# Cross-attention scores from stacks of key and query halves that pass through DRAM

## The chip, the cores and the metric

The kernel runs on one core of a Trainium2 chip. The metric is device time in microseconds (us) from the first to the last instruction, as the median of three runs. TensorE (PE; its weight loads are PEld) multiplies, VectorE (DVE) and ScalarE (ACT) read its results from PSUM, GpSimd (POOL) has little to do here, and SyncE (SP) issues most DMAs.

## The reference

Two layers, each a cross-attention and a feed-forward block, over `x` of 8 batches x 256 rows x 256 features. The part that the change touches is

```python
x = x + tanh(g_xattn[0]) * L0_xattn(layernorm(x), ctx_1024, ctx_1024, mask_Bx1xS2_bk0, ...)
...
x = x + tanh(g_xattn[1]) * L1_xattn(layernorm(x), ctx_1024, ctx_1024, mask_SxS2_fk0, mask_BxS2_bf0, ...)
```

with, in each, 16 heads of 16 features and 120 keys of a batch:

```python
scores = einsum('bhqd,bhkd->bhqk', Q, K) / 4      # Q: 256 rows, K: 120 rows
scores = where(mask, -inf, scores)                # layer 0; layer 1: NEG where masked, plus an additive 256x120 mask
out = softmax(scores) @ V ... @ Wo + bo
```

The feed-forward blocks (an attention with routed value and output experts, and a mixture of 12 experts) stay as they are.

## The kernel before

Six stages follow each other on all engines: set-up, cross-attention 0, feed-forward 0, cross-attention 1, and the mixture of experts in two parts. Float32 products are made of float16 halves: a tensor is a high and a low half, and a product is high x high + high x low + low x high (`matmul3`, lines 82 to 84).

`xattn_stage` walks over 8 tiles (one per batch) of 8 units. A unit is 128 query rows and 4 heads. In unit u each engine works through a written order with semaphores between the engines:

- PE: transposes of the probabilities of unit u-1 (line 560), product with V of unit u-3 (lines 82 to 84), one step of the next tile's front (below), a part of the last tile's output product (lines 581 to 590), and the scores of unit u+2 (lines 547 and 550, in layer 1 also three products with the additive mask, line 545).
- DVE: maxima of the scores of unit u (line 687), low half of the transposed probabilities of unit u-2 (line 691), the low half of the front step, and parts of the output.
- ACT: high half of the transposed probabilities of unit u-2 (line 481), the high half of the front step, then the exponentials of unit u (line 473).

The front of a tile has five steps through one PSUM bank, each of which goes PE, ACT, DVE before the next may begin: normalised x transposed (XN), context transposed (CTX), queries (Q), keys (K), values (V). It stands in units 0 to 4 of the tile before. Scores of unit u+2 wait on PE for the exponentials of unit u, because there are two score banks.

The scores of 4 heads are one product with the key mask over 480 columns (`mask_w` x `mb`) and, for each of two pairs of heads, three products over 32 rows and 240 columns: the pair's rows of `qt` against `km`, in which `spread_keys` (ACT, line 463) has put the keys of the even heads and zeros, and of the odd heads and zeros, side by side. SP loads the context and mask of a tile two tiles ahead.

Of the kernel before, what the change touches and what calls it, by code (L numbers as in the profile page):

```python
# [25 lines left out]
P = 128  # L26
# [103 lines left out]
def setup_stage(nc, a, s):  # L130

    with ExitStack() as ctx:
# [80 lines left out]
        def _(pool):  # L213
# [41 lines left out]
        def _(dve):  # L255
# [8 lines left out]
            dve.wait_ge(pool_step, 5)  # L264
# [5 lines left out]
            chain(dve.tensor_scalar(s.mask_w[:, 0], s.first[:].to_broadcast([P, P]), MASKED, None, ALU.mult))  # L270
            left = NEG
            for n in range(3):
                limb = bf16_part(left)
                left -= limb
                chain(dve.tensor_scalar(s.limb[:, n:n + 1], s.row_f[:], float(n), limb, ALU.is_equal, ALU.mult))
            chain(dve.tensor_reduce(s.first[:], s.limb[:], AX_X, ALU.add))
            dve.tensor_copy(s.mask_w[:, 1], s.first[:].to_broadcast([P, P]))
# [23 lines left out]
            dve.tensor_reduce(s.odd_of[:], s.head_of[:].rearrange("p (j i) -> p i j", i=2), AX_X, ALU.add)  # L301
# [41 lines left out]
BACK = 2 * TPB  # L343


def xattn_stage(nc, a, s, layer):
# [3 lines left out]
    with ExitStack() as ctx:  # L350
# [11 lines left out]
        km = two("km", [P, 2, C, 2, SK], F16)  # L362
# [24 lines left out]
        km_ready = sem("km_ready")  # L387
# [12 lines left out]
        ones_set = sem("ones_set")  # L400
# [16 lines left out]
        def _(sp):  # L417
            masks = (a["mask_Bx1xS2_bk0"].rearrange("b o k -> b (o k)"), a["mask_BxS2_bf0"])[layer]
            for b in range(B):
                if b >= 2:  # L420
                    sp.wait_ge(load_free, b - 1)
                sp.dma_start(c_in[b % 2][:], a["ctx_1024"][b]).then_inc(loaded[b % 2], 16)
                sp.dma_start(m_in[b % 2][:], masks[b:b + 1, :].partition_broadcast(P)).then_inc(loaded[b % 2], 16)
            if layer == 1:
                sp.wait_ge(ones_set, 6)
                sp.dma_start(s.rows_in[0:1, :], zeros[0:1, :]).then_inc(rows_zeroed, 16)
                sp.wait_ge(rows_zeroed, 16)

        @block.gpsimd
        def _(pool):  # L430
            chain = Chain(pool, ones_set)
# [4 lines left out]
            chain(pool.memset(zeros[:, D:D + 1].bitcast(I32), TOKENS))  # L436

        @block.scalar
        def _(act):
            def evacuate(b, j):  # L440
# [6 lines left out]
                elif j == Q_T:  # L447
                    for to in (qf[par], qt[par][:, 0]):
# [1626 lines left out]
```

## Time and profile before

| | us |
|---|---|
| median of three runs | 1441.53 (1438.38 to 1442.84) |
| span of the profiled execution, its first to last instruction | 1442.0 |
| cross-attention 0, from its first tile's first load to its last unit | about 49 to 246 |
| cross-attention 1 | about 751 to 973 |
| PE, DVE, ACT, POOL busy over the span | 1253.7, 1135.6, 903.7, 278.4 |

The trace gives no other duration of the profiled execution than its span, which is 0.5 us above the median and within the three runs. A busy PE in these views counts a matmul until its modelled end; neighbours overlap, so how long PE is held by a group is read from the start of the group to the start of what follows.

### The profile page before, as it was taken

The numbers are of one execution on the slowest core, as the hardware profiler recorded it, in microseconds if no ns is written. First come the engines' busy times: TensorE is split into PE (matmuls) and PEld (weight loads), VectorE is DVE, ScalarE is ACT, GpSimd is POOL, SyncE is SP. The second block draws the span as 40 slices with busy tenths as digits, with TensorE's granted clock in tenths as the row PEclk, the third lists the DMA queues.
The fourth block names the chain that finished last, engine by engine and source line by source line (L and its number), as shares of the span: only waits on it lengthen the run. The fifth ranks groups of instructions, "written<-read, shape, count | busy, mean of one in ns | idle before, by whom it ended". The sixth has DMA issues, their size and how long they took to land. (4 is left out here: it accounts for less than half of the span.)

```text
span 1442.0 us, 35263 instructions
## 1 busy us (share of the span) xinstructions
PE 1253.7 (87%) x13822; PEld 996.9 (69%) x13822; DVE 1135.6 (79%) x2068; ACT 903.7 (63%) x2071; POOL 278.4 (19%) x242
## 2 busy tenths in 40 slices
PE   1599998589989899889938999994699999999996
PEld 1376666367767767667725676763489999899995
DVE  5578887689999999999643777777688888888884
ACT  1477875158667677667624667663277677677762
POOL 2000000100000000000000000000236666666663
PEclk8689999799999999999666999995599999999998
DMA  8000000133452353352220000000867788778871
GB/s 231 12 9 9 6 2 2 41 93 74 114 146 67 101 151 76 100 151 73 68 66 9 5 9 5 2 2 1 290 225 227 227 249 245 222 231 250 234 189 30
DMA packets 172065, 152.96 MB, mean 106 GB/s; under 512 B 62589, under 2 KB 154386, under 8 KB 171906
## 3 DMA queue, kind: packets, MB, share of 16 engines
q1 hardware_dynamic: 151906, 129.51, 30.0%
q0 software_dynamic: 13936, 16.79, 6.1%
q10 hardware_dynamic: 6064, 4.46, 1.1%
q8 instruction: 110, 1.80, 0.5%
q14 instruction: 49, 0.40, 0.1%
HBM read 116.89 MB, written 36.70 MB: 107 GB/s over the span
## 5 line engine op out<-in xcount | busy, mean ns | idle before, releaser
L1857 POOL DMA_INDIRECT out<-m_yo,m_xg x70 | 161.5, 2307 | 135.9 <-DVE m_yo L1972 120.5
L1879 ACT ACTIVATE m_hf<-m_ps,m_bue 128x256 f32<-128x256 f32 x280 | 117.3, 471 | 106.5 <-PE m_ps L84 106.5
L82 PE MATMUL m_ps<-m_xt,m_us 128*128 128x256 f16 x560 | 153.7, 274 | 0.0
L83 PE MATMUL m_ps<-m_xt,m_us 128*128 128x256 f16 x560 | 153.7, 274 | 0.0
L84 PE MATMUL m_ps<-m_xt,m_us 128*128 128x256 f16 x560 | 153.6, 274 | 0.0
L82 PE MATMUL m_ps<-m_ds,m_hs 128*128 128x256 f16 x560 | 152.6, 273 | 0.3 <-DVE m_yo L1972 0.3
L84 PE MATMUL m_ps<-m_ds,m_hs 128*128 128x256 f16 x560 | 152.6, 273 | 0.0
L83 PE MATMUL m_ps<-m_ds,m_hs 128*128 128x256 f16 x560 | 152.6, 273 | 0.0
L473 ACT ACTIVATE x_pr<-x_ps,x_mx 128x120 f32<-128x120 f32 x512 | 143.3, 375 | 9.8 <-DVE x_mx L687 9.2
L1053 ACT ACTIVATE f_pr<-f_ps,f_nb 128x256 f32<-128x256 f32 x256 | 107.8, 477 | 66.0 <-DVE f_nb L1331 65.7
L481 ACT ACTIVATE x_pt<-x_ps 120x512 f16<-120x512 f32 x128 | 77.0, 602 | 86.2 <-PE x_ps L84 78.8
L691 DVE SCALAR_TENSOR_TENSOR x_pt<-x_ps,x_pt 120x512 f16<-120x512 f32 x128 | 88.2, 689 | 54.2 <-ACT x_pt L481 53.2
L1539 DVE SCALAR_TENSOR_TENSOR m_ds<-m_draw,m_ds 128x2048 f16<-128x2048 f32 x35 | 80.2, 2292 | 42.7 <-ACT m_ds L1527 42.7
L550 PE MATMUL x_ps<-x_km,x_qt 32*128 32x240 f16 x768 | 105.9, 273 | 0.0
L1335 DVE SCALAR_TENSOR_TENSOR f_pt<-f_ps,f_pt 128x512 f16<-128x512 f32 x128 | 87.5, 684 | 19.9 <-ACT f_pt L1023 19.8
L1962 DVE SCALAR_TENSOR_TENSOR m_hs<-m_hf,m_hs 128x512 f16<-128x512 f32 x140 | 96.9, 692 | 4.8
L550 PEld LDWEIGHTS x_ps<-x_km,x_qt 32*128 32x128 f16 x768 | 63.6, 96 | 53.0 <-issue 46.3
L1486 POOL DMA_INDIRECT m_xg<-expert_in,m_row_of x70 | 83.2, 1189 | 69.6 <-DVE m_row_of L1796 40.8
L82 PE MATMUL f_ps<-f_kt,f_qt 64*128 64x256 f16 x256 | 72.0, 282 | 25.5 <-ACT f_pr L1053 25.3
L1023 ACT ACTIVATE f_pt<-f_ps 128x512 f16<-128x512 f32 x128 | 79.0, 617 | 23.7 <-PE f_ps L84 23.5
L687 DVE TENSOR_REDUCE x_mx<-x_ps 128x4 f32<-128x480 f32 x128 | 83.5, 653 | 12.3 <-PE x_ps L550 9.8
L1331 DVE TENSOR_REDUCE f_nb<-f_ps 128x2 f32<-128x512 f32 x128 | 87.6, 685 | 2.0 <-PE f_ps L84 0.7
(367 smaller groups left out, 3832.7 us busy)
## 6 DMA issues: line engine op xcount, KB each, us to landing
m_uraw<-in_L_ffn_Wup SPq DMA_DIRECT2D x35, 1024.0 KB, 5.5
m_draw<-in_L_ffn_Wdown SPq DMA_DIRECT2D x35, 1024.0 KB, 5.8
head_values<-f_v_row SPq DMA_DIRECT2D x16, 520.0 KB, 5.5
f_vh<-head_values SPq DMA_DIRECT2D x16, 520.0 KB, 3.9
head_outputs<-f_at_row SPq DMA_DIRECT2D x16, 512.0 KB, 3.0
f_at_in_t<-head_outputs SPq DMA_DIRECT2D x16, 512.0 KB, 6.1
expert_values<-f_pv_row SPq DMA_DIRECT2D x8, 512.0 KB, 2.8
f_pv_in_t<-expert_values SPq DMA_DIRECT2D x8, 512.0 KB, 5.6
```

The lines of the kernel that those rows point to most:

```text
L82: pe.matmul(out, lhs[0], rhs[0], start=(n == 0), stop=False)
L83: pe.matmul(out, lhs[0], rhs[1], start=False, stop=False)
L84: last = pe.matmul(out, lhs[1], rhs[0], start=False, stop=(n == len(terms) - 1))
L473: ins = act.activation(pr[u % 2][:, h, :], S(u)[:, h, :], ACT.Exp, bias=mx[u % 2][:, h:h + 1])
L550: last = pe.matmul(S(u)[:, 2 * m:2 * m + 2, :], qt[par][rows, ql, m, ti * P:ti * P + P], km[par][rows, kl, m, :, :], start=False, stop=(m ...
L691: dve.scalar_tensor_tensor(pt[u % 2][:, 1], PT(u), SPLIT, pt[u % 2][:, 0], ALU.mult, ALU.subtract).then_inc(pt_done, 1)
L1053: ins = act.activation(pr[h % 2][:, ti, :], S(h)[:, ti, :], ACT.Exp, bias=nb[h % 2][:, ti:ti + 1])
L1331: dve.tensor_reduce(nb[h % 2][:], S(h), AX_X, ALU.max, negate=True).then_inc(s_max, 1)
L1335: dve.scalar_tensor_tensor(pt[h % 2][:, 1].rearrange("p c t q -> p (c t q)"), PT(h), SPLIT, pt[h % 2][:, 0].rearrange("p c t q -> p (c t q)"),
L1857: pool.indirect_dma_start(rows_of, bass.IndirectOffsetOnAxis(xg[j % RING][:, ti, D:D + 1].bitcast(I32), 0), yo[j % 2][:, ti, :], None, bou ...
L1879: ins = act.activation(hf[:, q, m, :], U(q)[:, m, :], ACT.Gelu, bias=weights.bue[par][:, 2 * q + m:2 * q + m + 1], scale=UNSPLIT)
L1962: dve.scalar_tensor_tensor(hs[par][:, 1, 2 * q:2 * q + 2, :], hf[:, q], SPLIT, hs[par][:, 0, 2 * q:2 * q + 2, :], ALU.mult, ALU.subtract). ...
```

## The change

For each tile the halves of the keys and queries, as they leave the front (`ks`, `qt`), are written to DRAM and read back into stacks: 32 rows of a pair of heads for each of the three terms, one under the other (96 rows), with the even head's keys in one half of the columns and the odd head's in the other and zeros elsewhere (set once). Rows 96 to 127 hold the key mask: constants on the query side (set once), mask x constant on the key side (`key_masks`, POOL, each tile). The scores of a pair are then one product over 128 rows and 240 columns. `spread_keys`, `km` and the mask product go; in layer 1 the three products with the additive mask stay. The front becomes CTX, XN, K, Q, V and begins two steps earlier: CTX and XN stand in units 6 and 7 of the tile two before, K, Q and V in units 0 to 2 of the tile before. POOL makes the normalised x of tiles 1 to 7. SP issues 11 more DMAs per tile. Core of the diff:

```diff
-XN_T, CTX_T, Q_T, K_T, V_ = range(5)
+CTX_T, XN_T, K_T, Q_T, V_ = range(5)
+XA_EARLY = 2
+TERMS = ((0, 0), (0, 1), (1, 0))
...
+def front_step(b, u):
+    if u >= XA_UNITS - XA_EARLY:
+        b, j = b + 2, u - (XA_UNITS - XA_EARLY)
+    else:
+        b, j = b + 1, u + XA_EARLY
+    return (b, j) if b < B and j < XA_FRONT and (b, j) >= (1, XA_EARLY) else None
...
+            def stack_keys(b):
+                par = b % 2
+                sp.wait_ge(front_done, XA_FRONT_CREDIT + XA_FRONT * b + K_T + 1)
+                sp.dma_start(k_d[par].rearrange("l p m k -> p l m k"), ks[par][:]).then_inc(rows_out, 16)
+                sp.wait_ge(rows_out, 16 * (2 * b + 1))
+                if b >= 2:
+                    sp.wait_ge(s_ready, XA_UNITS * (b - 1))
+                by_row = k_d[par].rearrange("l (r i d) m k -> l i d m r k", r=RG, i=2)
+                for n, (_, kl) in enumerate(TERMS):
+                    for i in range(2):
+                        at = ROWS32 * n + DK * i
+                        sp.dma_start(k_stack[par][at:at + DK, :, i, :].rearrange("d (m r) k -> d m r k", m=C),
+                                     by_row[kl, i]).then_inc(k_in, 16)
+            def stack_queries(b):
+                par = b % 2
+                sp.wait_ge(front_done, XA_FRONT_CREDIT + XA_FRONT * b + Q_T + 1)
+                sp.dma_start(q_d[par].rearrange("l p m q -> p l m q"), qt[par][:]).then_inc(rows_out, 16)
+                sp.wait_ge(rows_out, 16 * (2 * b + 2))
...
+            for b in range(B):
+                stack_keys(b)
+                stack_queries(b)
+                if b + 2 < B:
+                    load(b + 2)
...
+            for par in range(2):
+                chain(pool.memset(k_stack[par][:], 0.0))
+                chain(pool.tensor_copy(q_stack[par][MASK_AT:P].rearrange("p a q -> p (a q)"),
+                                        limb_q[MASK_AT:P].to_broadcast([P - MASK_AT, PAIRS * SQ])))
+            def key_masks(b):
...
+                chain(pool.tensor_scalar(k_stack[par][MASK_AT:P].rearrange("p a i k -> p (a i) k"),
+                                         bcast_mid(m_in[par][MASK_AT:P, :], H), limb_k[MASK_AT:P], None, ALU.mult))
...
-            def spread_keys(b):
...
             def score(b, u):
                 n, par = XA_UNITS * b + u, b % 2
                 if u == 0:
-                    pe.wait_ge(km_ready, b + 1)
-                    pe.wait_ge(mask_ready, b + 1)
+                    pe.wait_ge(pool_made, masks_made(layer, b))
+                    pe.wait_ge(k_in, 16 * 2 * STACK * (b + 1))
+                    pe.wait_ge(q_in, 16 * STACK * (b + 1))
...
-                pe.matmul(S(u), s.mask_w[:, layer, :], bcast_mid(mb[par][:], HG), start=first, stop=False)
                 for m in range(C):
-                    for n, (ql, kl) in enumerate(((0, 0), (0, 1), (1, 0))):
-                        last = pe.matmul(S(u)[:, 2 * m:2 * m + 2, :], qt[par][rows, ql, m, ti * P:ti * P + P],
-                                         km[par][rows, kl, m, :, :], start=False, stop=(m == C - 1 and n == 2))
+                    pair = RG * m + r
+                    last = pe.matmul(S(u)[:, 2 * m:2 * m + 2, :], q_stack[par][:, pair, ti * P:ti * P + P],
+                                     k_stack[par][:, pair, :, :], start=(layer == 0), stop=(layer == 0 or m == C - 1))
```

On PE, in a unit of cross-attention 0, the rows from the output's transposes (`x_cn`) to the first product with V, before:

```order
L581 MATMUL x_ps<-ident,x_cn 128x128 x2
L547 MATMUL x_ps<-x_mb,mask_w 128x480
L550 MATMUL x_ps<-x_km,x_qt 128x240 x6
L560 MATMUL x_ps<-ident,x_pr 120x128 x4
L82 MATMUL x_ps<-x_va,x_pt 128x17
```

and the same place now:

```order
L668 MATMUL x_ps<-ident,x_cn 128x128 x2
L637 MATMUL x_ps<-x_k_stack,x_q_stack 128x240 x2
L647 MATMUL x_ps<-ident,x_pr 120x128 x4
L82 MATMUL x_ps<-x_va,x_pt 128x17
L83 MATMUL x_ps<-x_va,x_pt 128x17
```

Seven products of the scores have become two; the names are `x_ps` for PSUM, `x_pr` for the probabilities, `x_pt` for their transposed halves and `x_va` for V.

On SP, cross-attention 0 loaded the context and the mask of a tile and nothing else, before:

```order
L422 DMA x0_ctx1<-in_ctx_1024 120x256
L423 DMA x0_mask1<-in_mask_Bx1xS2_bk0 128x120
L422 DMA x0_ctx0<-in_ctx_1024 120x256
L423 DMA x0_mask0<-in_mask_Bx1xS2_bk0 128x120
L350 UNCONDITIONAL_BRANCH
```

and now, from the first two tiles' loads to the third tile's, with the keys (`x0_ks0`) and queries (`x0_qt0`) on their way out and back:

```order
L447 DMA x0_ctx1<-in_ctx_1024 120x256
L448 DMA x0_mask1<-in_mask_Bx1xS2_bk0 128x120
L453 DMA x0_keys0<-x0_ks0 128x2x240
L461 DMA x0_k_stack0<-x0_keys0 16x8x120 x6
L467 DMA x0_queries0<-x0_qt0 128x2x512
L472 DMA x0_q_stack0<-x0_queries0 32x8x256 x3
L447 DMA x0_ctx0<-in_ctx_1024 120x256
```

The queries' write stands behind the keys' write and six reads, and the first score of a tile waits for all eleven.

On DVE, from the update of x (`bn` and `mv` are its statistics) in unit 1 to unit 3 of a middle tile, before:

```order
L117 BN_AGGR mv<-bn 128x2
L687 TENSOR_REDUCE x_mx<-x_ps 128x4
L691 SCALAR_TENSOR_TENSOR x_pt<-x_ps,x_pt 120x512
L660 SCALAR_TENSOR_TENSOR x_ct<-x_ps,x_ct 128x240
L687 TENSOR_REDUCE x_mx<-x_ps 128x4
L691 SCALAR_TENSOR_TENSOR x_pt<-x_ps,x_pt 120x512
L665 TENSOR_TENSOR x_qt<-x_qf,x_qt 128x512
L698 RECIPROCAL x_rs<-x_ps 128x16
```

and now:

```order
L117 BN_AGGR mv<-bn 128x2
L779 TENSOR_REDUCE x_mx<-x_ps 128x4
L783 SCALAR_TENSOR_TENSOR x_pt<-x_ps,x_pt 120x512
L755 TENSOR_TENSOR x_qt<-x_qf,x_qt 128x512
L779 TENSOR_REDUCE x_mx<-x_ps 128x4
L783 SCALAR_TENSOR_TENSOR x_pt<-x_ps,x_pt 120x512
L767 SCALAR_TENSOR_TENSOR x_vf<-x_ps,bv 120x256
L770 CAST x_va<-x_vf 120x16x16
```

The query halves (`x_qt`) are made one unit earlier, in unit 2, behind the keys of unit 1; the context's half (`x_ct`) has left these units, and the values (`x_vf`, `x_va`) have come in.

## Rows read from the trace of the kernel before

**Rows 1.** The page, part 1: busy us, share of the span, instructions.
```profile
PE 1253.7 (87%) x13822; PEld 996.9 (69%) x13822; DVE 1135.6 (79%) x2068; ACT 903.7 (63%) x2071; POOL 278.4 (19%) x242
```

**Rows 2.** Busy time by stretch: three steady tiles of layer 0, four of layer 1.
```profile
core 0: us, PE busy (x) PEld busy (x) DVE busy (x) ACT busy (x) POOL busy (x), PEclk, DMA share, GB/s
112.86:179.79 66.93, 62.49 (x723) 47.05 (x720) 56.22 (x130) 53.00 (x157) 0.00 (x0) 1.00 0.03 8
798.07:898.64 100.57, 100.57 (x1058) 71.16 (x1056) 75.02 (x166) 69.53 (x208) 0.00 (x0) 1.00 0.03 7
```

**Rows 3.** Groups by shape, 112.86 to 179.79: busy, mean ns, idle before, releaser.
```profile
L691 DVE SCALAR_TENSOR_TENSOR x_pt<-x_ps,x_pt 120x512 f16<-120x512 f32 x24 | 16.5, 688 | 4.5 <-ACT x_pt L481 4.1
...
L463 ACT ACTIVATE x_km<-x_ks,odd_of 128x480 f16<-128x480 f16 x6 | 3.9, 717 | 0.0
...
L450 ACT ACTIVATE x_qt<-x_ps,bqk 128x256 f16<-128x256 f32 x6 | 2.5, 480 | 0.0
...
L630 DVE TENSOR_SCALAR x_xn<-x,mv,rstd 128x256 f32<-128x256 f32 x6 | 2.2, 406 | 0.0
L665 DVE TENSOR_TENSOR x_qt<-x_qf,x_qt 128x512 f16<-128x512 f32 x3 | 2.1, 692 | 4.6 <-ACT x_qt L450 4.6
```

**Rows 4.** Timeline of PE: start, duration, line, instructions, at the full clock.
```profile
142.47 0.27 PE L82 MATMUL x_ps<-x_xt,w_q 128*128 128x256 f16 x1
142.58 0.27 PE L83 MATMUL x_ps<-x_xt,w_q 128*128 128x256 f16 x1
...
231.06 0.38 PE L547 MATMUL x_ps<-x_mb,mask_w 128*128 128x480 bf16 x1
231.37 0.78 PE L550 MATMUL x_ps<-x_km,x_qt 32*128 32x240 f16 x6
232.08 0.65 PE L560 MATMUL x_ps<-ident,x_pr 128*120 128x128 f32 x4
```

**Rows 5.** DMA issues of the whole run: KB each, median us to landing.
```profile
head_outputs<-f_at_row SPq DMA_DIRECT2D x16, 512.0 KB, 3.0
f_at_in_t<-head_outputs SPq DMA_DIRECT2D x16, 512.0 KB, 6.1
...
value_mix<-f_mix_row SPq DMA_DIRECT2D x8, 128.0 KB, 1.8
...
x_mask<-in_mask_Bx1xS_bk SPq DMA_DIRECT2D x8, 15.0 KB, 2.7
```

**Rows 6.** Timeline of SP in feed-forward 0: a write, then its read back.
```profile
311.23 0.36 SPq L904 DMA_DIRECT2D expert_values<-f_pv_row  x1
316.14 0.36 SPq L910 DMA_DIRECT2D f_pv_in_t<-expert_values  x1
```

**Rows 7.** Busy time by stretch: head, first tile and last tile of each layer.
```profile
48.90:65.77 16.87, 8.57 (x44) 5.33 (x44) 5.05 (x15) 4.43 (x10) 1.12 (x5) 0.60 0.13 26
65.77:90.55 24.78, 24.36 (x183) 16.41 (x182) 14.48 (x31) 16.32 (x49) 0.00 (x0) 0.67 0.03 7
224.69:242.50 17.81, 15.91 (x197) 11.91 (x194) 14.46 (x31) 13.79 (x43) 0.00 (x0) 1.00 0.01 1
751.20:770.04 18.84, 10.35 (x47) 6.17 (x48) 5.14 (x16) 4.43 (x10) 1.12 (x5) 0.50 0.10 22
770.04:798.07 28.03, 28.03 (x192) 17.00 (x192) 14.31 (x29) 15.95 (x48) 0.00 (x0) 0.73 0.03 7
948.92:968.50 19.58, 19.58 (x217) 13.38 (x215) 13.26 (x26) 11.79 (x37) 0.00 (x0) 1.00 0.00 1
```

**Rows 8.** Timeline of the head of layer 0: queries, keys, the keys' low half.
```profile
55.09 0.39 PE L82 MATMUL x_ps<-x_xt,w_q 128*128 128x256 f16 x1 [0.91 <-DVE x_ct L660]
...
60.22 0.23 PE L82 MATMUL x_ps<-x_ct,w_k 128*128 128x120 f16 x1 [2.39 <-DVE x_qt L665]
...
62.03 0.41 DVE L670 TENSOR_TENSOR x_ks<-x_kf,x_ks 128x240 f16<-128x240 f32 x1
```

**Rows 9.** Groups on POOL: busy, mean ns, idle before.
```profile
L1011 POOL TENSOR_TENSOR f_mix_row<-f_mix,f_mix_row 128x256 f16<-128x256 f32 x8 | 6.3, 790 | 0.0
...
L435 POOL MEMSET x_zeros<- 128x272 f32 x2 | 0.6, 324 | 0.1
```

**Rows 10.** One DVE line of feed-forward 0: count, duration min/median/max in ns.
```profile
L1316 DVE TENSOR_TENSOR f_spread_z<-f_mask_in_t,f_same_t x16: 1193/1218/1703, 372.8 to 730.8; 128x2048 f16<-128x2048 f16 x16
```

More of the change, by code:

```diff
@@ L269, in _ @@
             dve.tensor_scalar(s.e16[:], s.first[:].to_broadcast([P, P]), SPLIT, None, ALU.mult)
[L270 to L277, printed above, removed]
             dve.tensor_copy(s.ident_b[:], s.ident[:])
@@ L361, in xattn_stage @@
         ks = two("ks", [P, 2, C, SK], F16)
-        km = two("km", [P, 2, C, 2, SK], F16)
+        q_stack = two("q_stack", [P, PAIRS, SQ], F16)
+        k_stack = two("k_stack", [P, PAIRS, 2, SK], F16)
+        limb_q, limb_k = sb("limb_q", [P, 1]), sb("limb_k", [P, 1])
+        q_d = [nc.dram_tensor(f"{t}queries{i}", (2, P, C, SQ), F16).ap() for i in range(2)]
+        k_d = [nc.dram_tensor(f"{t}keys{i}", (2, P, C, SK), F16).ap() for i in range(2)]
         vf = two("vf", [SK, D])
@@ L418, in _, with load @@
             masks = (a["mask_Bx1xS2_bk0"].rearrange("b o k -> b (o k)"), a["mask_BxS2_bf0"])[layer]
-            for b in range(B):
+            def load(b):
                 if b >= 2:
                     sp.wait_ge(load_free, b - 1)
+                    sp.wait_ge(pool_made, masks_made(layer, b - 2))
                 sp.dma_start(c_in[b % 2][:], a["ctx_1024"][b]).then_inc(loaded[b % 2], 16)
                 sp.dma_start(m_in[b % 2][:], masks[b:b + 1, :].partition_broadcast(P)).then_inc(loaded[b % 2], 16)
+            def stack_keys(b):
[11 more added lines that the diff above has]
+                                     by_row[kl, i]).then_inc(k_in, 16)
@@ L424, in _ @@
+            load(0)
+            load(1)
+            sp.wait_ge(pool_made, POOL_LINKS[layer])
+            for b in range(B):
[3 more added lines that the diff above has]
+                    load(b + 2)
             if layer == 1:
-                sp.wait_ge(ones_set, 6)
+                sp.wait_ge(pool_made, 6)
                 sp.dma_start(s.rows_in[0:1, :], zeros[0:1, :]).then_inc(rows_zeroed, 16)
@@ L430, in _ @@
         def _(pool):
-            chain = Chain(pool, ones_set)
+            chain = Chain(pool, pool_made)
             for par in range(2):
@@ L489, in _ @@
                 evacuate(0, j)
-            spread_keys(0)
+            for j in range(XA_EARLY):
+                evacuate(1, j)
             for b in range(B + 1):
@@ L502, in _ @@
                         exps(b, u)
-                    if b < B - 1 and u == 5:
-                        spread_keys(b + 1)
         @block.tensor
@@ L595, in _ @@
                 project(0, j)
-            pe.wait_ge(ones_set, 4)
+            for j in range(XA_EARLY):
+                project(1, j)
+            pe.wait_ge(pool_made, POOL_LINKS[layer])
             score(0, 0)
@@ L719, in _ @@
             find_live(0)
+            masks(1)
             for j in range(XA_FRONT):
                 evacuate(0, j)
+            for j in range(XA_EARLY):
+                evacuate(1, j)
             for b in range(B + 1):
```

105 lines of the change are left out of this document (69 added, 36 removed).

## The prediction

> **What bounds the kernel now.** I read the page first: PE is busy for 87% of the span and VectorE for 79% [rows 1], but that is a mean over stages with different limits, so what the change is worth must be read inside the two cross-attentions. The view of busy time by stretch gives them, cut from one tile's first maxima to a later tile's [rows 2]. In layer 0 three tiles take 66.93 us, 22.31 each; PE is busy 62.49 us, VectorE 56.22 and ScalarE 53.00, so that no engine alone sets the pace. In layer 1 four tiles take 100.57 us, 25.14 each, and PE is busy for all of it, VectorE for 75.02. The reader should see that layer 1 is held by PE and layer 0 by PE, VectorE and ScalarE in turns. The granted clock is 1.00 (2.4 GHz) in both.
>
> The groups of instructions in the layer 0 stretch say where VectorE's idle time lies [rows 3]. Of 66.93 - 56.22 = 10.7 us, 3.57 per tile, 4.6 us (1.53 per tile) stand ahead of the low half of the queries, for ScalarE's four activations; 4.5 us (1.5 per tile) ahead of the low half of the transposed probabilities, also for ScalarE; 0.54 per tile is scattered. Both waits go back to PE, which comes late with products that ScalarE must read. The timeline of PE prices the scores of a unit [rows 4]: from the mask product at 231.06 to the next group at 232.08 they hold PE for 1.02 us, 0.31 for the mask and 0.71 for the six small products.
>
> **The scores.** The two products of 240 columns that come in their place are not in the trace. Their nearest row is the query projection, 128 rows and 256 columns at a spacing of 0.11 us with its own weights each time [rows 4]: 0.22 for two. Below that is nothing; above it stand two of today's 32-row products, 2 x 0.12. I take 0.26, with something for the start after a wait. A unit gives PE back 0.76 us, a tile 8 x 0.76 = 6.1 us.
>
> **Layer 1, steady tiles.** If PE remained the only bound, a tile would take 25.14 - 6.1 = 19.05 us. VectorE then has 18.76 busy (75.02 / 4) less 0.81 for the normalised x that goes to POOL (2 x 406 ns [rows 3]), 17.95, so the two engines are within 1.1 us and will wait for each other, as they do in layer 0 today, where PE idles for (66.93 - 62.49) / 3 = 1.5 us per tile. With that, 20.55 us, a gain of 4.6. Bounds: 19.05 without such waits; 17.95 + 3.57 = 21.5 with all of layer 0's VectorE idle time.
>
> **Layer 0, steady tiles.** PE's load falls to about 16, and VectorE leads: 18.74 - 0.81 = 17.93 busy. The scattered 0.54 stays, and the 1.5 ahead of the probabilities, since in the light units ScalarE's exponentials still stand ahead of the half that VectorE waits for. The wait for the queries shrinks but can't go: ScalarE makes four activations of 480 ns in a row while VectorE has only the 688 ns of the probabilities to do beside them [rows 3]; 4 x 0.48 - 0.69 = 1.2 at most, some overlap between the four, I take 0.8. Sum 20.8 us, a gain of 1.5. Bounds: 18.7 without the probabilities' wait and the scattered part, 21.5 if only the 0.81 comes off. `spread_keys` frees ScalarE of 2 x 717 ns per tile [rows 3]; since ScalarE is busy for 17.7 of 22.3, this is counted in no term.
>
> Six tiles of each layer are steady: 6 x 1.5 = 9 and 6 x 4.6 = 27.6 us.
>
> **First and last tiles.** The first tile takes 24.78 and 28.03 us at a mean clock of 0.67 and 0.73, with PE busy for all but 0.4 us [rows 7]. PE's saving is at least 6.1 and more at the low clock, but VectorE (14.5) and ScalarE (16.3) are near: I take 4 and 5, between 2 and 9. The last tile has no front; PE is busy for 15.91 of 17.81 and all of 19.58 us [rows 7]. ScalarE's 13.8 and VectorE's 14.5 set a floor; I take 3 and 4, between 1 and 6.
>
> **The head of a layer.** Before the first score nothing hides the round trip. The keys' low half ended 62.44 - 48.90 = 13.5 us into layer 0, with 60.22 - 55.09 = 5.1 us of queries ahead of it [rows 8]. Now the keys come first, at 8.4, and about 1 us later because VectorE first waits for the second tile's mask: 9.5. The queries end at 14.6 to 15. SP's part is not in the trace as such; a quiet write lands in 1.8 us and a quiet small load in 2.7 [rows 5], an issue takes 0.36 [rows 6]. Keys: 0.36 + 1.8 + 6 x 0.36 = 4.3, done issuing before the queries are there. Queries: 0.36 + 2.0 + 3 x 0.36 + 2.7 = 6.1, so 21.1, and 0.5 to the first maxima: 21.6 against 16.87 [rows 7], 4.7 later. In layer 1 the additive mask adds to this and to 18.84 alike, with about the same result. POOL adds something: SP's first keys wait until it has filled the stacks, 2 x 1920 elements set and 2 x 2048 copied. By its memset row (324 ns for 272) that is 9.5 us, by its two-operand row (790 ns for 256) 24.5 [rows 9]; these have one operand or none, so near the first: ready at 11 to 13, 1.3 us on the path. I take 6 us per layer; bounds 4.5 and 20 (all at the second row's rate).
>
> **The round trip in steady tiles: nothing.** The keys end in unit 1 and the first score of the next tile stands at the end of unit 6: five of eight units, 13.0 us of 20.8. The chain is 4.3 + 6.1 = 10.4 us if the queries are ready in time, which they are (unit 2). What hides it is units 2 to 6; without that cover 10.4 us would stand in each tile. Behind a late chain everything on PE waits, since PE goes in order.
>
> **POOL's new work** per tile (the key masks, 1920 elements over 32 rows, 2.3 to 5.9 us by the two rates [rows 9], and twice 256 elements, 0.3 to 0.8) fits into a tile. But it runs beside VectorE. A VectorE instruction with two operands in SBUF takes 1218 ns in the middle and 1703 at the longest [rows 10]; the long ones are the six of sixteen that run beside a POOL instruction. Three such instructions stand in a tile (the low halves of keys, queries and values). The masks begin when the last scores of their buffer are issued (unit 5) and end by the next unit 0; the three stand in units 1 to 3. By these rows nothing is added. The Trainium skill (SBUF — State Buffer, SBUF: two separate sides) says that the two engines share a pair of ports which one holds for a whole instruction while the other stops, so that a meeting would cost all that is left of the masks' instruction and not 0.5 us; by it the sum would be the third rival's. The rows agree that there is a stop, and show it only beside POOL instructions under 1 us.
>
> **The clock** speaks against layer 0. With seven products turned into two, PE is busy less, and in stretches where it waits often the granted clock is the lower one (1.2 GHz) for a part: 0.67 in the first tile, 0.60 in the head [rows 7]. In the slowest light units a spell at 1.2 GHz is likely in some tiles; I take 0.5 us per tile, 3.5 us, between 0 and 12. Layer 1 keeps its three wide products per unit. The set-up loses a few short VectorE instructions, hidden behind ScalarE's and PE's work there: nothing.
>
> **The sum.** Layer 0: -9 - 4 - 3 + 3.5 + 6 = -6.5. Layer 1: -27.6 - 5 - 4 + 6 = -30.6. From the profiled 1442.0: 1404.9; the profile lies 0.5 above the median of the runs shown, so 1404.4, and I predict **1404 us**.
>
> **Rivals.** (1) *The stacks come late, and the kernel is slower.* In feed-forward 0 a read of what was just written is issued 4.9 us after the write [rows 6], and a read there lands in 6.1 at the median [rows 5]. Three hops (keys out, queries out, queries back) of 4.9 instead of about 2.2 make the chain 18.5, 5.5 us too long in each of 14 tiles: 1404 + 77 = 1481. It decides at 37 / 14 = 2.6 us too long, hops of 3.9. For it: SP takes everything in order. Against: those rows move 512 KB while the DMA engines work; here they are idle (0.03 [rows 2]), and 128 KB landed in 1.8. Chance 0.10, a fifth of it within 0.3% of before. (2) *The clock falls in every tile of layer 0*, so its steady and last tiles gain nothing: 1404 + 9 + 3 - 3.5 = 1412.5. For it: less PE work in the same waits. Against: 1.00 throughout the steady stretches now. 0.13. (3) *POOL holds up VectorE*: one meeting per tile at half of the masks' 4.1 us: 14 x 2.05 = 29, 1433. 0.05. (4) *POOL fills the stacks at the slow rate*: 2 x 10 more in the heads, 1424. 0.03. (5) *The engines don't wait for each other* and both layers reach 18.7 and 19.05: 6 x 2.1 + 6 x 1.5 = 21.6 better, 1382. 0.07.
>
> **How the numbers follow.** The forecast has the remaining 0.62, with an own range of 1390 to 1418 (about 0.8 us per tile over 14 tiles, and the heads). A change of 0.3% (4.3 us) is about what a measurement of this kernel can tell from none. All cases but the first are faster: 0.90; same 0.02, slower 0.08. The range 1386 to 1426 leaves out rivals 1, 3 and most of 5.
>
> **What would show it.** Tiles of 20 to 21.5 us in both layers between first maxima, with PE below VectorE in busy time in layer 0; the two score products about 0.26 us before the transposes; first maxima some 6 us later in each layer; the last of the stacks' DMAs landing 2 to 3 us before the next tile's first score; no wait of PE on a DMA in steady tiles. Such a wait in each tile would make the prediction wrong at once, as would a granted clock well below 1 in layer 0's steady tiles, or heads of 30 us.

## The result and the profile after

The changed kernel takes 1435.2 us (median of 14 runs), the kernel before 1439.0 (14 runs). The ratio on record is 0.9964, 95% interval 0.9949 to 0.9979; one of the 14 runs took 5249.6 us and is not in it. The change makes the kernel faster by 0.2 to 0.5%, some 4 to 5 us, where 37 were forecast. The profiled execution has a span of 1433.8 us against 1442.0.

Part 1 of the page of the changed kernel, to set beside [rows 1]:

```profile
PE 1162.0 (81%) x13182; PEld 964.6 (67%) x13182; DVE 1152.7 (80%) x2025; ACT 882.9 (62%) x2039; POOL 407.1 (28%) x299
```

PE lost 92 us of work. VectorE has 43 instructions fewer and is busy 17 us longer: that contradiction is the first trace of what happened. Busy time by stretch: the head of layer 0 (from the first load's issue to the first maxima), its first tile, four steady tiles, and the same for layer 1, to set beside [rows 2, 7].

```profile
core 0: us, PE busy (x) PEld busy (x) DVE busy (x) ACT busy (x) POOL busy (x), PEclk, DMA share, GB/s
47.12:75.92 28.80, 9.78 (x46) 6.39 (x47) 12.27 (x18) 4.12 (x10) 24.24 (x18) 0.50 0.19 49
75.92:95.62 19.70, 12.59 (x143) 10.56 (x142) 14.93 (x27) 14.85 (x47) 5.93 (x2) 0.91 0.21 57
121.46:217.13 95.67, 68.34 (x802) 60.07 (x801) 78.27 (x165) 65.26 (x200) 29.67 (x12) 0.86 0.18 46
763.27:794.35 31.08, 10.97 (x48) 6.78 (x49) 14.12 (x17) 4.12 (x10) 24.94 (x22) 0.55 0.18 44
794.35:815.42 21.07, 15.75 (x146) 11.29 (x145) 12.52 (x24) 13.97 (x45) 5.62 (x2) 0.91 0.20 54
837.47:926.44 88.97, 75.11 (x899) 60.58 (x897) 76.61 (x153) 65.28 (x201) 30.24 (x13) 1.00 0.19 50
```

A steady tile takes 23.92 us in layer 0 (22.31 in [rows 2], 20.8 forecast), at a granted clock of 0.86 where it was 1.00, and 22.24 in layer 1 (25.14 before, 20.55 forecast). From first maxima, last maxima and first loads of the two traces the span divides as follows (us).

| | before | after | change | forecast |
|---|---|---|---|---|
| head of layer 0 | 17.04 | 28.80 | +11.8 | +6 |
| its first tile | 24.78 | 19.70 | -5.1 | -4 |
| its six steady tiles | 134.14 | 143.84 | +9.7 | -9 and +3.5 for the clock |
| its last tile, to the last maxima | 15.10 | 15.03 | -0.1 | -3 |
| head of layer 1 | 19.04 | 31.08 | +12.0 | +6 |
| its first tile | 28.03 | 21.07 | -7.0 | -5 |
| its six steady tiles | 150.85 | 132.96 | -17.9 | -27.6 |
| its last tile | 18.79 | 14.19 | -4.6 | -4 |
| set-up; feed-forward 0; all behind layer 1 | 1034.2 | 1027.2 | -1.6, -2.4, -3.0 | 0 |

So the forecast is missed in three places: layer 0's steady tiles by 15 us, layer 1's by 10, the heads by 12. Where PE waits in the four steady tiles of layer 0 (view of waits: us in all, times, longest):

```profile
PE x_ps L668 <- DVE x_cn L793: 15.6, 9, 1.9
PE x_ps L82 <- DVE x_qt L755: 5.8, 4, 1.5
PE x_ps L637 <- ACT x_pr L560: 5.4, 4, 1.4
```

No DMA is among them. The largest wait is for the context `x_cn` of L793, 3.9 us per tile (the first experiment shows that only a part of it is new). The timelines of POOL, VectorE and PE around one of these show why:

```profile
163.62 5.12 POOL L514 TENSOR_SCALAR x_k_stack<-x_mask,x_limb_k 32x1920 f16<-32x1920 uint8 x1 [16.47 <-PE x_ps L637]
168.84 1.22 POOL L523 TENSOR_SCALAR x_xn<-x,mv,rstd 128x256 f32<-128x256 f32 x1
...
166.66 0.25 DVE L790 RECIPROCAL x_rs<-x_ps 128x16 f32<-128x16 f32 x1
166.95 1.83 DVE L792 TENSOR_SCALAR x_rs<-x_rs,x_live 128x16 f32<-128x16 f32 x1
168.81 0.42 DVE L793 TENSOR_TENSOR x_cn<-x_ps,x_rs 128x256 f32<-128x256 f32 x1
...
169.38 0.66 PE L668 MATMUL x_ps<-ident,x_cn 128*128 128x128 f32 x2 [1.92 <-DVE x_cn L793]
```

POOL's key masks (L514) end at 168.74, and L792, 16 elements per row from SBUF to SBUF, ends at 168.78. It ran 1.83 us; its neighbours, which read PSUM, ran beside the same POOL instruction at their usual length (L790 0.25). PE then stood 1.92 us, and its transposes came out at 0.66 for two where [rows 4] has 0.65 for four: the lower clock. The lines of VectorE that met POOL (count, shortest / median / longest in ns, first and last start in us, form):

```profile
L792 DVE TENSOR_SCALAR x_rs<-x_rs,x_live x16: 233/234/2571, 92.2 to 262.2; 128x16 f32<-128x16 f32 x16
L730 DVE TENSOR_SCALAR x_keep<-x_mask x8: 225/1692/1921, 766.6 to 927.0; 128x120 f32<-128x120 uint8 x8
L761 DVE CAST x_ks<-x_kf x16: 284/285/3920, 57.9 to 932.0; 128x240 f16<-128x240 f32 x16
L755 DVE TENSOR_TENSOR x_qt<-x_qf,x_qt x16: 691/692/2067, 66.7 to 936.3; 128x512 f16<-128x512 f32 x16
```

L792 met it once in each of tiles 0 to 5 of layer 0; in the four steady tiles above its excess is 1.30 us on average. L730, the mask's conversion in unit 0, met it in five tiles of layer 1, 1.47 us each. L761 and L755 met it in the heads, 3.6 and 1.4 us in layer 0. They did so in two ways: L761, with one operand, ended 0.14 us behind L514, but L755, which subtracts one tensor in SBUF from another, was only slowed and ended 0.97 us before L514 did.

### The profile page after: what moved, and what is told of

Same layout as the page of the kernel before. It is cut to its first block and busy times, and to the rows that moved or that the text cites. A ratio compares the mean times of both kernels' runs of the same rounds, so it can differ in the third digit from the quotient of the medians.

```text
span 1433.8 us, 34239 instructions
## 1 busy us (share of the span) xinstructions
PE 1162.0 (81%) x13182; PEld 964.6 (67%) x13182; DVE 1152.7 (80%) x2025; ACT 882.9 (62%) x2039; POOL 407.1 (28%) x299
## 5 line engine op out<-in xcount | busy, mean ns | idle before, releaser
L514 POOL TENSOR_SCALAR x_k_stack<-x_mask,x_limb_k 32x1920 f16<-32x1920 uint8 x16 | 82.0, 5123 | 194.5 <-PE x_ps L637 194.0
L1099 POOL CAST f_mix_row<-f_mix 128x256 f16<-128x256 f32 x8 | 5.1, 637 | 373.6 <-DVE f_mix L1361 373.6
L783 DVE SCALAR_TENSOR_TENSOR x_pt<-x_ps,x_pt 120x512 f16<-120x512 f32 x128 | 88.1, 688 | 28.4 <-ACT x_pt L568 27.8
L1429 DVE SCALAR_TENSOR_TENSOR f_pt<-f_ps,f_pt 128x512 f16<-128x512 f32 x128 | 87.5, 684 | 18.2 <-ACT f_pt L1117 18.1
L1580 POOL DMA_INDIRECT m_xg<-expert_in,m_row_of x70 | 79.5, 1135 | 69.2 <-DVE m_row_of L1890 40.8
L779 DVE TENSOR_REDUCE x_mx<-x_ps 128x4 f32<-128x480 f32 x128 | 83.3, 651 | 6.0 <-PE x_ps L637 4.6
```

Of the source, the lines that this page charges most:

```text
L779: dve.tensor_reduce(mx[u % 2][:], S(u), AX_X, ALU.max, negate=True).then_inc(s_max, 1)
L783: dve.scalar_tensor_tensor(pt[u % 2][:, 1], PT(u), SPLIT, pt[u % 2][:, 0], ALU.mult, ALU.subtract).then_inc(pt_done, 1)
L1429: dve.scalar_tensor_tensor(pt[h % 2][:, 1].rearrange("p c t q -> p (c t q)"), PT(h), SPLIT, pt[h % 2][:, 0].rearrange("p c t q -> p (c t q)"),
```

## The experiments

The theory: a POOL instruction holds VectorE's instructions from SBUF to SBUF until it ends; in layer 0 PE waits behind that and its clock falls; the heads hold the same meetings. The rivals: the way through DRAM and the longer front set the pace; or the clock is low because PE has less to do. Ratios are to the kernel before, with their interval. The kernel before ran again beside each group of runs, with medians of 1438.5 us (masks_two_tiles to head_order), 1441.3 (both, stall_put_back, masks_in_words, no_round_trip) and 1437.7 (words_all and both best ones), so medians of different groups compare to about 3 us only. A steady tile is the mean of four (before, in layer 0, one of them took 22.59 us and the others 22.31). masks_two_tiles and no_round_trip leave work out; the other runs compute everything.

| run | median | ratio | head, layer 0 | tile (clock) | head, layer 1 | tile |
|---|---|---|---|---|---|---|
| before | 1439.0 | 1 | 17.0 | 22.4 (1.00) | 19.0 | 25.1 |
| changed | 1435.2 | 0.9964 | 28.8 | 23.9 (0.86) | 31.1 | 22.2 |
| masks_two_tiles | 1406.3 | 0.9784 (0.9758 to 0.9811) | 28.8 | 21.4 (0.94) | 31.2 | 20.8 |
| no_meeting | 1400.2 | 0.9744 (0.9722 to 0.9767) | 28.6 | 20.2 (0.97) | 31.0 | 20.6 |
| masks_in_pieces | 1404.3 | one run | 24.7 | 21.5 (0.94) | 27.6 | 21.0 |
| head_order | 1430.5 | 0.9949 (0.9931 to 0.9967) | 25.0 | 23.8 (0.86) | 27.8 | 22.2 |
| both | 1399.6 | 0.9712 (0.9683 to 0.9741) | 24.9 | 20.5 (0.98) | 27.2 | 20.6 |
| stall_put_back | 1411.4 | 0.9801 (0.9764 to 0.9838) | 28.9 | 22.1 (0.89) | 31.3 | 20.6 |
| masks_in_words | 1401.1 | one run | 24.8 | 21.3 (0.94) | 27.7 | 20.8 |
| no_round_trip | 1400.6 | one run | 28.7 | 20.2 (0.99) | 31.4 | 20.6 |
| words_all | 1398.5 | one run | 24.4 | 21.3 (0.94) | 26.3 | 20.8 |
| best | 1391.0 | 0.9673 (0.9659 to 0.9686) | 24.3 | 20.2 (0.98) | 25.4 | 20.6 |
| best_xn_first | 1385.0 | 0.9635 (0.9622 to 0.9648) | 21.7 | 20.2 (0.96) | 23.0 | 20.6 |

**masks_two_tiles.** The cause taken away on POOL.

```diff
             def key_masks(b):
...
+                if b >= 2:
+                    chain(pool.memset(spare[:], 0.0))
+                    return
```

> The changed kernel, with the key masks written by POOL for tiles 0 and 1 only; the later tiles find the masks of those two in the stacks (left out: the masks of six tiles in each layer; the heads are as they were). Theory: POOL's instruction of 5.12 us holds VectorE's instructions from SBUF to SBUF until it ends, once per steady tile: L792 in layer 0 at 1.59 us where it takes 0.23 alone, L730 in layer 1 at 1.69 where it takes 0.23. Then both fall to 0.23 in tiles 1 to 6, the tiles of layer 0 go from 23.8 to about 22.4 or below and those of layer 1 from 22.25 to about 20.8: 12 tiles x 1.4 = 17 us, 1417, and some 1405 if the granted clock of layer 0 (0.86) comes back to 1.00 with it. Rival a, the way through DRAM or the longer chain of the front sets the tile: the tiles stay within 0.3 us, 1434. Rival b, the clock of layer 0 is low because PE has less to do: it stays at 0.86 or below and layer 0 gains 1.4 per tile at most.

The median fell 29 us below the changed kernel's. Lines L796 and L734 here are L792 and L730 there:

```profile
L796 DVE TENSOR_SCALAR x_rs<-x_rs,x_live x16: 233/234/236, 92.0 to 242.3; 128x16 f32<-128x16 f32 x16
L734 DVE TENSOR_SCALAR x_keep<-x_mask x8: 212/213/1925, 745.8 to 900.7; 128x120 f32<-128x120 uint8 x8
...
113.97:199.40 85.43, 61.61 (x803) 54.87 (x801) 72.73 (x165) 65.39 (x201) 7.73 (x10) 0.94 0.20 52
817.05:900.10 83.05, 74.88 (x898) 60.60 (x897) 70.71 (x153) 65.18 (x201) 7.73 (x10) 1.00 0.20 53
```

Layer 1's tiles stand at 20.76 us, layer 0's at 20.88, and at 21.7 to 22.0 in the two that hold a spell at the lower clock. Both rivals predicted otherwise and fall: PE's work is what it was in the changed kernel, and the clock is back at 0.94. In layer 1 the tile lost 1.48 us (22.24 against 20.76), as long as L730 was held; in layer 0 it lost 2.6 to 3.0 for a hold of 1.30. PE's wait for `x_cn` is 8.9 us in the four tiles here (15.6 in the changed kernel): 2.2 us per tile of it stand there without the meeting.

**no_meeting.** The cause taken away on VectorE, POOL as it was; the whole computation.

```diff
-                    chain(dve.tensor_scalar(rs[:, ti, :], rs[:, ti, :], live[b % 2][:], None, ALU.mult))
+                    dve.scalar_tensor_tensor(heads_of, O(ti)[:, :, 0:DK], live[b % 4][:], bcast(rs[:, ti, :], DK),
+                                             ALU.mult, ALU.mult).then_inc(o_done, 1)
...
-                        chain(dve.tensor_tensor(kf[par][:], kf[par][:], bcast_mid(keep[par][:], C), ALU.mult))
+                        chain(dve.scalar_tensor_tensor(kf[par][:], bcast_mid(m_in[par][:], C), 0.0, kf[par][:],
+                                                       ALU.is_equal, ALU.mult))
```

> The whole computation, POOL as in the changed kernel; VectorE's instructions that met POOL in steady tiles are gone: in layer 0 the division's result is multiplied by the live flag within the product that reads PSUM, and the flag is reduced from the mask itself; in layer 1 the keys are multiplied by the mask itself. Theory (POOL holds VectorE): what the run without later masks gives in the tiles, and 0.3 to 0.5 us per tile more for the instructions saved; in the heads the masks' conversions no longer stand behind POOL's fills, -0.6 us in layer 0 and -3 in layer 1: about 1408 to 1412, 1400 if the clock comes back. Rival (POOL's work itself, or the chain, sets the tile): only the instructions saved, 14 x 0.4 = 6 us, 1428.

The time is 1400, at the lower end. POOL is as busy in the tiles as in the changed kernel (30.25 us in four, 29.67 there), so its work costs nothing by itself; the meeting does. The heads did not shorten (28.6 and 31.0), against my expectation: the conversions saved there only let VectorE reach the keys' cast sooner, which waits for the same end of L514.

**masks_in_pieces.** The masks of a tile as eight POOL instructions.

```diff
+                for n in range(PIECES):
+                    at = H // PIECES * n
+                    chain(pool.tensor_scalar(rows[:, at:at + H // PIECES], bcast_mid(m_in[par][MASK_AT:P, :], H // PIECES),
+                                             limb_k[MASK_AT:P], None, ALU.mult))
```

> The key masks of a tile as eight POOL instructions of 240 elements instead of one of 1920. If VectorE is held until the one POOL instruction that runs has ended, L792 and L730 take at most 0.23 + 0.7 = 0.9 us, by the mean 0.6, and the tiles come down by about 1 us, 1421. If VectorE is held as long as POOL has such work to do, they stay at 1.6 and the time at 1434 or a little above for the longer work.

POOL works longer for it (8 x 0.89 us instead of 5.12), and the kernel is 31 us faster, twice the gain that was expected. L796 takes 0.30 at most, L734 0.40 at the median: VectorE waits for one POOL instruction, not for POOL's work, and here the one that runs is nearly over. The heads shorten by 4.1 and 3.5 us, by the same means.

**head_order.** POOL does all of tile 0 first; the second stack is set after the first score.

```diff
+            set_stacks(0)
             key_masks(0)
             for b in range(1, B):
                 normalised_x(b)
+                if b == 1:
+                    pool.wait_ge(s_ready, 1)
+                    set_stacks(1)
+                    pool.wait_ge(front_done, XA_FRONT_CREDIT + XA_FRONT * 2)
                 key_masks(b)
```

> The whole computation; only the order of POOL's work in the head of a layer is other: first the stacks and the masks of tile 0, then its part of tile 1; the stacks of tile 1 are set after the first score and its masks after its values, and SP waits for each stack alone. Theory: in the head too VectorE is held by POOL (the keys' cast L761 3.92 us in layer 0 where it takes 0.28 alone, the queries' half L755 2.07 for 0.69), 5 us in layer 0 and 4.5 in layer 1 (L758, L761, L755): first maxima about 5 us sooner after the layer's first load in each (28.8 and 31.1 now), 1424; the tiles as in the changed kernel. Rival, the DMAs set the head: within 1 us, 1433.

The median, 1430.5, lies nearer the rival's 1433 than 1424. Heads 3.8 and 3.3 us shorter, not 5: with VectorE free, the queries' write stood 0.8 us behind SP's six reads of the keys (queries ready at 62.22, write issued at 62.99). And layer 0 gave part back in its second tile, 28.4 us, because the masks of tile 1 now ran into another conversion:

```profile
90.40 5.12 POOL L515 TENSOR_SCALAR x_k_stack<-x_mask,x_limb_k 32x1920 f16<-32x1920 uint8 x1
...
91.10 4.50 DVE L733 CAST x_mb<-x_mask 128x120 bf16<-128x120 uint8 x1
95.64 0.69 DVE L788 SCALAR_TENSOR_TENSOR x_pt<-x_ps,x_pt 120x512 f16<-120x512 f32 x1
```

**both** is the edits of no_meeting and head_order together.

> The whole computation: the kernel without meetings in its tiles and the new order of POOL's work in the head, together. Expected: tiles of 20.2 and 20.6 us as without meetings, heads 4 us shorter in each layer as in the run with the new order and up to 3 us more in layer 1, where the masks' conversions (3.6 us behind POOL's fills) are gone: 1398 - 4 - 4 - 2 = 1388 for the profiled execution. Rival: the heads are held by SP's DMAs once VectorE is free, and the two gains overlap: 1392.

Neither number came: the profiled execution takes 1398.0 us, no_meeting's 1397.8, and the intervals of the two ratios overlap. The heads gain 3.7 and 3.9 us, and layer 0's first tiles take 19.4, 23.0 and 21.3 where they took 17.0, 20.2 and 20.2: in the first two the keys' cast (L754) meets the moved fills and masks, 1.54 and 1.55 us instead of 0.28. Moving a meeting is not removing it.

**stall_put_back.** On no_meeting, VectorE stands as long as POOL held it, without POOL.

```diff
+                if layer == 0 and ti == 0 and b < B - 2:
+                    dve.wait_ge(pool_made, POOL_LINKS[0])
+                    chain(dve.tensor_reduce(spare[:], zeros[:].unsqueeze(1).to_broadcast([P, 4, WIDE]), AX_X, ALU.max))
```

> The kernel without meetings, with one VectorE instruction of about 1.3 us put where L792 was held (tiles 0 to 5 of layer 0, before the product that PE's transposes wait for; it reduces a buffer of zeros that nothing uses, all else is computed). POOL has no part in it. Theory: a stall of that size at that place is enough for what layer 0 lost: PE stands, the granted clock falls to about 0.86 behind it, and the tiles take 22.5 to 23.5 us where they took 20.19: 6 x 2.8 = 17 us. Rival a: a stall costs its own length, 21.5 us per tile, clock 0.97: 8 us. Rival b: the low clock came from something else of POOL's work: tiles below 21.5, clock 0.97.

```profile
113.85 1.29 DVE L782 TENSOR_REDUCE x_spare<-x_zeros 128x4 f32<-128x1088 f32 x1
115.17 0.48 DVE L785 SCALAR_TENSOR_TENSOR x_cn<-x_ps,x_live,x_rs 128x256 f32<-128x256 f32 x1
...
115.80 0.66 PE L667 MATMUL x_ps<-ident,x_cn 128*128 128x128 f32 x2 [1.44 <-DVE x_cn L785]
```

1.29 us of VectorE cost 1.9 us per tile (22.1 against 20.2), and the clock fell from 0.97 to 0.89: PE stands at the same place, 1.44 us, and its next transposes are slow. That is between theory (22.5 to 23.5) and rival a (21.5), and the single tiles show both: 21.5 us where the clock is 0.93, and 22.6 to 22.7 where it is 0.84 or 0.85. So a stall here costs its length, and more where the clock falls behind it; but in the changed kernel 1.30 us of hold goes with 2.6 to 3.0 us (23.9 against 21.4, or against the 20.88 of an undisturbed tile). What makes the other 0.7 to 1.1 us was not settled.

**masks_in_words and words_all.** A row of masks is made once and copied as 32-bit words; in words_all the fills too.

```diff
+                chain(pool.tensor_scalar(row16[par][MASK_AT:P], m_in[par][MASK_AT:P, :], limb_k[MASK_AT:P], None, ALU.mult))
+                chain(pool.tensor_copy(k_stack[par][MASK_AT:P].rearrange("p a i k -> p (a i) k").bitcast(I32),
+                                       bcast_mid(row16[par][MASK_AT:P].bitcast(I32), H)))
```

> The whole computation, as the changed kernel, but the key masks are made once as 120 float16 (POOL), and copied over the 16 heads as 60 words of 32 bits each: 960 elements in place of 1920. POOL's two instructions of the normalised x, which write 32-bit numbers, stretched VectorE by 0.24 us at most. If it is the 16-bit output that makes POOL hold VectorE, the copy holds nothing and L792 and L730 take 0.23; if any POOL instruction holds, they are held for what is left of a copy of 1 to 2.5 us. In both cases tiles of 20.9 to 22 us in layer 0 and about 21 in layer 1, heads 4 us shorter, 1400 to 1410.

> The whole computation, as the run with masks in words, and POOL also sets and fills the stacks as 32-bit words: 960 and 1024 elements each, where it was 1920 (1.69 us) and 2048 (1.89 us) of 16 bits. VectorE's conversions of the masks in the head stand beside these fills; they took 1.65 and 1.92 us in layer 1, where they take 0.21 alone. If POOL holds VectorE only with 16-bit outputs, they take 0.2 to 0.5 now; if with any fill or copy, 0.85 to 1.0. The head of layer 1 shortens by 1.5 to 3 us (27.7 now), layer 0's by up to 1 (24.8): 1396 to 1398.

The copy takes 0.98 us, with 0.59 for the row, where L514 took 5.12. It is over before L792 comes, so the first run could not tell which outputs hold. The second could, in the head of layer 1:

```profile
742.00 0.94 POOL L508 MEMSET x_k_stack<- 128x960 int32 x1
743.01 1.04 POOL L509 COPY x_q_stack<-x_pair 32x1024 int32<-32x1024 int32 x1
744.10 0.90 POOL L508 MEMSET x_k_stack<- 128x960 int32 x1
...
741.88 0.22 DVE L734 TENSOR_SCALAR x_keep<-x_mask 128x120 f32<-128x120 uint8 x1 [2.48 <-DMA x_mask<-in_mask_BxS_bf]
743.29 0.83 DVE L734 TENSOR_SCALAR x_keep<-x_mask 128x120 f32<-128x120 uint8 x1 [1.19 <-DMA x_mask<-in_mask_BxS_bf]
```

The second conversion ran 0.83 us, and ended 0.07 us behind the copy of 32-bit words beside it (at 744.05). A 32-bit output holds too; that the 16 bits do it is refuted. What the words give is shortness.

**no_round_trip.**

```diff
-                stack_keys(b)
-                stack_queries(b)
+                if b < 2:
+                    stack_keys(b)
+                    stack_queries(b)
+                else:
+                    sp.wait_ge(front_done, XA_FRONT_CREDIT + XA_FRONT * b + Q_T + 1)
```

> The kernel without meetings, and the way through DRAM is left out from tile 2 on in both layers (left out: the stacks keep the keys and queries of tiles 0 and 1). If the round trip is hidden in steady tiles, as the prediction had it, the tiles stay at 20.19 and 20.61 us and the time at 1398 within 2 us. If SP's eleven DMAs per tile, or their traffic, cost something, the tiles shorten: by 0.5 us each it would be 1392.

Four steady tiles of each layer, no_meeting's first:

```profile
111.33:192.08 80.75, 59.10 (x803) 53.58 (x802) 70.08 (x153) 64.85 (x201) 30.25 (x13) 0.97 0.21 55
808.16:890.61 82.45, 74.46 (x899) 60.31 (x897) 70.83 (x150) 65.08 (x201) 30.99 (x13) 1.00 0.20 54
...
113.11:193.84 80.73, 58.58 (x802) 52.89 (x801) 70.04 (x153) 64.58 (x201) 30.25 (x13) 0.99 0.03 7
810.05:892.47 82.42, 74.45 (x899) 60.31 (x897) 70.80 (x149) 65.08 (x201) 30.97 (x13) 1.00 0.03 7
```

80.73 and 82.42 us against 80.75 and 82.45: the round trip costs nothing in steady tiles.

**best and best_xn_first.** no_meeting with the words; then also the first tile's normalised x ahead of its context.

```diff
+HEAD = (XN_T, CTX_T, K_T, Q_T, V_)
+def turn(b, j):
+    return HEAD.index(j) if b == 0 else j
...
-                pe.wait_ge(front_done, XA_FRONT * b + j + 1)
+                pe.wait_ge(front_done, XA_FRONT * b + turn(b, j) + 1)
...
+            evacuate(0, HEAD[0])
             masks(0)
             masks(1)
-            for j in range(XA_FRONT):
+            for j in HEAD[1:]:
                 evacuate(0, j)
```

> The whole computation: no meetings in the tiles, and POOL's masks, settings and fills as 32-bit words, in the changed kernel's order. If what was found adds up: tiles of 20.19 and 20.61 us as without meetings (152 and 160 from first to last maxima), heads of 24.5 and 25 us: 1397.8 - 4 - 6 = 1388. Rival, the shorter heads are given back in the first tile as in the run with both changes (5 us at the lower clock): 1393.

> As the kernel before it in this list, and in the first tile the normalised x, which waits for no load, is transposed ahead of the context again, as in the kernel before the change. The head of the changed order begins with the context's load (3.4 us to its product). Expected 1.5 to 2.5 us less in each head, 1384; if the head is held by the DMAs behind the keys alone, the keys still leave that much sooner, so less than 1 would mean that another wait is ahead (the masks on VectorE).

```profile
45.20:69.54 24.34, 9.79 (x46) 6.40 (x47) 6.63 (x17) 4.12 (x10) 13.52 (x21) 0.50 0.22 58
106.67:187.48 80.81, 58.94 (x802) 53.31 (x800) 70.09 (x153) 64.62 (x201) 13.78 (x15) 0.98 0.21 55
729.05:754.44 25.39, 10.98 (x48) 6.82 (x49) 6.09 (x14) 4.12 (x10) 14.44 (x25) 0.50 0.21 54
...
46.10:67.78 21.68, 9.75 (x46) 6.39 (x47) 6.40 (x16) 4.12 (x10) 13.75 (x21) 0.50 0.25 65
727.81:750.84 23.03, 10.95 (x48) 6.74 (x49) 6.81 (x14) 4.12 (x10) 14.73 (x25) 0.50 0.23 60
```

What was found adds up: the tiles of no_meeting, heads of 24.3 and 25.4, a first tile of 16.9 us that gives nothing back; the profiled execution takes 1386.3 (first three rows), the five spans 1389.2 at the median, where 1388 was expected. The old order in the first tile takes 2.7 and 2.4 us more off the heads (last two rows). It is the fastest kernel here, 1385.0 us, 3.65% below the kernel before.

## Why the prediction was wrong

**The step that failed** is the one on POOL's new work: "By these rows nothing is added." It asked the right question, where POOL's masks lie, and had them right (from the last scores of their buffer to the next unit 0). It then looked for VectorE instructions with two operands in SBUF, as in [rows 10], and found three, in other units. The ones that were held have one tensor operand in SBUF: L792 and L730, in units 7 and 0, and in the heads the casts. They were in the program in plain sight. The Trainium skill (SBUF — State Buffer, SBUF: two separate sides) states that one of the two engines gets a shared pair of ports for a whole instruction and the other stops, and counts among VectorE's cases the two-port performance modes as well as two SBUF inputs. The trace agrees for L792, which ended 0.04 us behind L514, after 1.83 us instead of 0.23; it does not for the two-input L755, which went on beside L514 and took 2.07 us instead of 0.69. The prediction quoted the first half of the rule and priced it as rival 3 at 1433 us, with a chance of 0.05; the profiled execution took 1433.8. The number is partly luck, since it had no meetings in the heads and no clock. What the term "nothing" should have held: 1.47 us in a tile of layer 1, 2.6 to 3.0 in a tile of layer 0, and about 5 in each head. Two of the prediction's own signs of being wrong came with it, the clock of 0.86 in layer 0's steady tiles and heads of 29 and 31 us.

**The scores, the steady tiles.** Two products hold PE 0.20 us (0.26 taken), from their start to the transposes behind them:

```profile
161.55 0.37 PE L637 MATMUL x_ps<-x_k_stack,x_q_stack 128*128 128x240 f16 x2
161.75 0.60 PE L647 MATMUL x_ps<-ident,x_pr 128*120 128x128 f32 x4
```

With the meetings gone, layer 1's tile takes 20.6 to 20.8 us (20.55 taken) and layer 0's 20.88, or 20.19 with the instructions saved (20.8 taken). The sums over waits and busy time were right, in layer 0 also term by term: in masks_two_tiles VectorE is busy 18.2 us per tile (17.9 taken), waits 1.0 for the queries (0.8 taken) and 1.3 for the probabilities (1.5 taken). The hold came on top.

**The clock.** Taken as +3.5 us from less PE work. Most spells came with the stall: 0.86 with it, 0.94 to 0.99 without, for the same products, and in the four steady tiles the granted clock fell to its lower level within 0.5 us of each end of a held L792. Some came without: the two slow tiles of masks_two_tiles cost 1.9 us together, about half of what was taken. (The reading behind the term was weak: the 0.67 of the first tile [rows 7] stands with PE busy for all but 0.4 us.) Rival 2, which would have had the lower clock in every tile for want of work, falls; so does rival 1: no wait of PE for a DMA stands in the changed kernel's steady tiles. Only the first tiles show one, for the queries' reads, 1.4 us in layer 0 and 3.1 in layer 1.

```profile
150.34 0.37 SPq L453 DMA_DIRECT2D x_keys<-x_ks  x1
...
158.47 1.87 SPq L472 DMA_DIRECT2D x_q_stack<-x_queries  x3
...
165.36 0.36 PE L637 MATMUL x_ps<-x_k_stack,x_q_stack 128*128 128x240 f16 x2 [1.35 <-ACT x_pr L560]
```

From the keys' write to the last landing the chain is 150.34 to about 162.6, 12.3 us where 10.4 was taken (the last of the three reads is issued near 159.7, and a read lands 2.8 us later at the median); the score that needs it started at 165.36, behind ScalarE.

**The heads.** +6 taken, +11.8 and +12.0 measured. Without meetings they are +7.3 and +6.4 (best, in which POOL's own work is shorter too), so what VectorE lost to POOL cost about 4.5 and 5.7. Inside the rest a term was missed: the head now begins with the context, which waits for its load (2.7 and 2.4 us, best_xn_first), so that in layer 0 of best the keys' low half ended 11.3 us after the first load, where 9.5 was taken. And SP takes 0.63 us per read of a stack, not 0.36, which set the queries' write 0.8 us behind the queries where VectorE was free (head_order, best). POOL's fills took 7.2 us (9.5 taken), and ended 9.3 us after the first load (11 to 13 taken): the first row was the right one. Timeline of VectorE, POOL and SP in layer 0's head:

```profile
57.88 3.92 DVE L761 CAST x_ks<-x_kf 128x240 f16<-128x240 f32 x1 [2.12 <-ACT x_kf L550]
66.71 2.07 DVE L755 TENSOR_TENSOR x_qt<-x_qf,x_qt 128x512 f16<-128x512 f32 x1 [4.44 <-ACT x_qt L546]
...
56.52 5.13 POOL L514 TENSOR_SCALAR x_k_stack<-x_mask,x_limb_k 32x1920 f16<-32x1920 uint8 x1
64.62 5.12 POOL L514 TENSOR_SCALAR x_k_stack<-x_mask,x_limb_k 32x1920 f16<-32x1920 uint8 x1
...
62.35 0.38 SPq L453 DMA_DIRECT2D x_keys<-x_ks  x1
64.20 4.01 SPq L461 DMA_DIRECT2D x_k_stack<-x_keys  x6
68.80 0.38 SPq L467 DMA_DIRECT2D x_queries<-x_qt  x1
70.97 1.87 SPq L472 DMA_DIRECT2D x_q_stack<-x_queries  x3
```

**First and last tiles** came out as taken or better (-5.1 and -7.0 for -4 and -5; -4.6 for -4), but for layer 0's last one (-0.1 for -3), whose granted clock is 0.77. **The rest** was 7 us shorter, with nothing forecast. Feed-forward 0 and the mixture have the same code in all kernels here. They take 511.2 and 474.3 us before, and from 507.5 to 509.2 and from 470.7 to 474.0 among the kernels with the change that compute everything; whether the change has a part in it is open.

## What to carry to other kernels

When work moves to GpSimd, list every VectorE instruction from SBUF to SBUF that can start while a GpSimd instruction runs, whatever its number of operands, and look at who waits for it: a 0.23 us instruction held for 1.3 us more cost 2.6 us or more per tile in layer 0, and one held for 1.47 cost 1.48 in layer 1. Then remove the meeting (fuse the instruction into one that reads PSUM, reduce instead of convert), or make the GpSimd instruction short (words instead of halves, pieces); moving it only finds the next one. A forecast that takes several engines to their limit should price such meetings before it counts the gain.

## What the runs showed of the hardware

- Held to the end: VectorE's casts and its products with one tensor operand, from SBUF to SBUF, beside the masks' multiply (L514), setting, casting or copying on GpSimd. They ended 0.03 to 0.14 us behind it (L792, L730, L761, and L733 of head_order). A product of one element per row (`x_live`) was not: 0.15 us as ever, beside the fills here and beside the masks in no_meeting.
- Only slowed: VectorE's products of two tensors in SBUF. Beside L514, L755 took 2.07 us instead of 0.69 and L758 2.51 instead of 0.40; they ended 0.97 and 1.26 us before it.
- Not every GpSimd instruction holds VectorE. Beside L523 (32-bit subtract and multiply, 1.22 us) the conversion L728 took its usual 0.21 us, and the keys' cast in the kernel without meetings 0.52 at most instead of 0.28, while the GpSimd instruction took 1.40 us. Beside a piece of 240 mask elements (masks_in_pieces) the keys' cast took 0.43 us and ended 0.29 before the piece. What decides was not found; output width does not (words_all).
- VectorE's reductions and all that read PSUM ran beside any of them at their usual length (L737 0.27, L779 0.65), its statistics beside L523 too (L116 0.43).
- The masks in eight pieces took POOL 7.1 us instead of 5.12, and as one row and a copy of words 1.57.
